# A diffusion-transformer block on one core: order of the max rows, the x load and its statistics, and attention-value products in blocks of four units with six probability buffers

### What does this kernel compute?

```python
def _L0_cond_ref(x, c, ...):
    ada = silu(c) @ W_ada + b_ada
    shift_msa, scale_msa, gate_msa, shift_mlp, scale_mlp, gate_mlp = split(ada, 6, axis=-1)
    h = layernorm(x) * (1.0 + scale_msa) + shift_msa        # EPS = 1e-6
    qkv = (h @ W_qkv + b_qkv).reshape(b, l, 3, H, D)
    q, k, v = qkv[:, :, 0], qkv[:, :, 1], qkv[:, :, 2]
    scores = einsum('blhd,bmhd->bhlm', q * D ** -0.5, k)
    o = einsum('bhlm,bmhd->blhd', softmax(scores), v).reshape(b, l, c)
    x = x + gate_msa * (o @ W_proj + b_proj)
    h = layernorm(x) * (1.0 + scale_mlp) + shift_mlp
    x = x + gate_mlp * (gelu(h @ W_fc1 + b_fc1) @ W_fc2 + b_fc2)
    return x
```

### What was edited?

In `mrow` the first of the three rows is issued as soon as ScalarE has written it, the others as their parts are written. The x of entry b + 2 is loaded into `xs` during the MLP of entry b (that of entry 1 at the start), behind the `mrow` of the next entry's pass 0 and the store of the first half of the output; its statistics stand in VectorE's list in the steps k = 13 to 16 (those of entry 1 in the first attention). The store of the second half and the load of `x1` move behind the next entry's `mrow` of pass 1. The products with V come in two blocks of two units and seven of four, each two units after the last exponential that it reads, and the probabilities rotate through six buffers, two of them over `oH` and `oL`. The multiplication by the MLP gate is made for each tile by itself. Other moves are seen in the diff.

```diff
@@ -87,7 +87,9 @@
         hAH, hAL, hAR = sb("hAH", [P, KC, L], f32r), sb("hAL", [P, KC, L], f32r), sb("hAR", [P, L], f32r)
         hMH, hML, hMR = sb("hMH", [P, KC, L], f32r), sb("hML", [P, KC, L], f32r), sb("hMR", [P, L], f32r)
 
+        o_at = nc.sbuf_base
         oH, oL = sb("oH", [P, NG, HL], f32r), sb("oL", [P, NG, HL], f32r)
+        PrX = nc.alloc_sbuf_tensor_at("PrX", [P, 2, 2, L], f32, offset=o_at)
         o_hi, o_lo, o_rest = sb("o_hi", [P, KC, HL], f32r), sb("o_lo", [P, KC, HL], f32r), sb("o_rest", [P, HL], f32r)
         oN = sb("oN", [P, HT, 3 * P], f32)
         oS = sb("oS", [P, L], f32)
...
...
@@ -177,7 +179,7 @@
 
         EARLY = 4
         LATE = [(g, n) for g in (2, 3) for n in range(EARLY if g == 2 else 0, N1)]
-        LATE_IN_UNIT = [2, 1, 1, 2, 2, 2, 1, 1] + [2, 2, 2, 2, 1, 1, 2, 2] + [1, 1]
+        LATE_IN_UNIT = [2, 1, 1, 2, 2, 2, 1, 1] + [2, 2, 2, 2, 1, 2, 1, 1] + [2, 1]
         LATE_AT = [LATE[sum(LATE_IN_UNIT[:u]):sum(LATE_IN_UNIT[:u + 1])] for u in range(NG * U)]
         assert sum(LATE_IN_UNIT) == len(LATE)
 
@@ -196,6 +198,16 @@
         def row_slots(k):
             return SLOT_OF.get(k, (0, 1, 2))
 
+        SLOT = [Pr[:, i, :, :] for i in range(4)] + [PrX[:, i, :, :] for i in range(2)]
+        BLOCKS = [range(0, 2), range(2, 4)] + [range(i, i + TT) for i in range(TT, NG * U, TT)]
+        NB = len(BLOCKS)
+
+        def block_of(i):
+            return next(k for k, r in enumerate(BLOCKS) if i in r)
+
+        def blocks_at(i):
+            return [k for k, r in enumerate(BLOCKS) if r[-1] + 2 == i]
+
         def first_batch(b):
             return isinstance(b, int) and b == 0
 
@@ -223,11 +235,14 @@
 
         def mrow(sp, b, p):
 
-            sp.wait_ge(mstep, 3 * (NG * b + p + 1))
-            h0 = p % 2 * 2 * G
-            for q in range(HT):
-                t0 = (p // 2 * HT + q) * P
-                for j in range(3):
+            i, h0 = NG * b + p, p % 2 * 2 * G
+            for j in range(3):
+                if j == 0:
+                    sp.wait_ge(m0, i + 1)
+                else:
+                    sp.wait_ge(mstep, 3 * i + j + 1)
+                for q in range(HT):
+                    t0 = (p // 2 * HT + q) * P
                     sp.dma_start(QS[MROW + j:MROW + j + 1, h0:h0 + 2 * G, t0:t0 + P],
                                  mr[q * 2 * G:(q + 1) * 2 * G, p % 2, j, :]).then_inc(d_mrow[p % 2], 16)
 
@@ -283,28 +298,37 @@
                 sp.dma_start(QS[i * D:(i + 1) * D, hs, :], part(j, q0)).then_inc(d_stk[g], 16)
                 sp.dma_start(KS[i * D:(i + 1) * D, hs, :], part(k, k0)).then_inc(d_stk[g], 16)
 
+        def load_xs(sp, b):
+
+            sp.wait_ge(t1, 3 * b)
+            if b > 1:
+                sp.wait_ge(t2, 4 * (b - 1))
+            sp.wait_ge(v_init, 1)
+            sp.dma_start(xs[:, :, 0:C], x[b].rearrange("(t p) c -> p t c", p=P)).then_inc(d_x, 16)
+
+        def store(sp, b, q):
+            sp.wait_ge(yt, 2 * b + q + 1)
+            sp.wait_ge(v_init, 1)
+            sp.dma_start(out[b, q * 2 * P:(q + 1) * 2 * P, :].rearrange("(t p) c -> p t c", p=P),
+                         x1[:, 2 * q:2 * q + 2, :]).then_inc(d_out, 16)
+
         def body(sp, b, more):
             mrow(sp, b, 1)
-            if more:
-                sp.wait_ge(yd, 2 * b + 1)
-                sp.wait_ge(t1, 3 * b + 3)
-                sp.wait_ge(v_init, 1)
-                sp.dma_start(xs[:, :, 0:C], x[b + 1].rearrange("(t p) c -> p t c", p=P)).then_inc(d_x, 16)
+            if b > 0:
+                store(sp, b - 1, 1)
+                sp.wait_ge(d_out, 16 * 2 * b)
+                load_x1(sp, b)
             for g in (2, 3):
                 mrow(sp, b, g)
             if more:
                 front(sp, b + 1)
                 mrow(sp, b + 1, 0)
-            for i in range(2):
-                sp.wait_ge(yt, 2 * b + i + 1)
-                sp.wait_ge(v_init, 1)
-                sp.dma_start(out[b, i * 2 * P:(i + 1) * 2 * P, :].rearrange("(t p) c -> p t c", p=P),
-                             x1[:, 2 * i:2 * i + 2, :]).then_inc(d_out, 16)
+            store(sp, b, 0)
+            if b + 2 < B:
+                load_xs(sp, b + 2)
             if more:
+                sp.wait_ge(yd, 2 * b + 4)
                 load_gate(sp, b + 1)
-                sp.wait_ge(d_out, 16 * 2 * (b + 1))
-                sp.wait_ge(v_init, 1)
-                load_x1(sp, b + 1)
 
         @block.sync
         def _(sp):
@@ -355,9 +379,11 @@
             load_gate(sp, 0)
             mrow(sp, 0, 0)
             load_x1(sp, 0)
+            load_xs(sp, 1)
             for b in range(B - 1):
                 body(sp, b, True)
             body(sp, B - 1, False)
+            store(sp, B - 1, 1)
             sp.wait_ge(d_out, 16 * 2 * B)
 
 
@@ -466,21 +492,22 @@
                               QS[0:MROW + 3, g * G + j, half_of(p // 2)], start=True, stop=True)
             i.then_inc(p2, 1)
 
-        def values(b, p, k):
-            pe = nc.tensor
+        def values(b, k):
+            pe, units = nc.tensor, BLOCKS[k]
+            p = units[0] // U
             if k == 0:
-                if p == 0:
-                    pe.wait_ge(mxd, N1 * (NG * b + 2) + EARLY + 3)
-                    pe.wait_ge(vf, TT * (b + 1))
-                else:
-                    pe.wait_ge(osd, NG * b + p)
-            pe.wait_ge(ex, U * (NG * b + p) + 2 * k + 2)
-            for u in (2 * k, 2 * k + 1):
+                pe.wait_ge(mxd, N1 * (NG * b + 2) + EARLY + 3)
+                pe.wait_ge(vf, TT * (b + 1))
+            elif units[0] % U == 0:
+                pe.wait_ge(osd, NG * b + p)
+            pe.wait_ge(ex, U * NG * b + units[-1] + 1)
+            for i in units:
+                u = i % U
                 g, kb = p % 2 * 2 + u // TT, u % TT
                 for j in range(G):
-                    i = pe.matmul(Cb[32 * j:32 * j + 32, half_of(u // TT)], V[:, kb, g * G + j, :],
-                                  Pr[:, u % 4, j // 2, half_of(j % 2)], start=(kb == 0), stop=(kb == TT - 1))
-            i.then_inc(av, 1)
+                    m = pe.matmul(Cb[32 * j:32 * j + 32, half_of(u // TT)], V[:, kb, g * G + j, :],
+                                  SLOT[i % len(SLOT)][:, j // 2, half_of(j % 2)], start=(kb == 0), stop=(kb == TT - 1))
+            m.then_inc(av, 1)
 
         def to_tokens(b, p):
 
@@ -594,20 +621,22 @@
                     if (p, u) == (2, 2):
                         pe.wait_ge(om, NG * b + 1)
                         max_rows(b, 3)
-                    if u == 1 and p > 0:
-                        values(b, p - 1, TT - 1)
+                    if u < 3:
+                        for k in blocks_at(p * U + u):
+                            values(b, k)
                     if u == 4 and p > 0:
                         to_tokens(b, p - 1)
                     if (p, u) == (2, 6):
                         to_channels(b, 0, more)
                     if (p, u) == (3, 1):
                         project(b, 0)
-                    if u in (3, 5, 7):
-                        values(b, p, (u - 3) // 2)
+                    if u >= 3:
+                        for k in blocks_at(p * U + u):
+                            values(b, k)
             if more:
                 qk_tile(b + 1, QKT - 1)
             norm_chunks(b, 0)
-            values(b, NG - 1, TT - 1)
+            values(b, NB - 1)
             if more:
                 v_front(b + 1, 0)
             to_tokens(b, NG - 1)
@@ -689,6 +718,8 @@
                               start=(m == 0 and j == 0), stop=(m == FM - 1 and j == 2))
             if t == 1:
                 i.then_inc(f2, 1)
+            elif m == FM - 1:
+                i.then_inc(f2t, 1)
 
         @block.tensor
         def _(pe):
@@ -786,21 +817,20 @@
                 if isinstance(b, int) and b == 0:
                     act.wait_ge(v_wq, 6)
                 else:
-                    act.wait_ge(av, TT * NG * b)
+                    act.wait_ge(av, NB * b)
             act.activation(V[:, t, :, 0:D], v_bank(b, t)[:, 0:C].rearrange("p (h d) -> p h d", h=H), ACT.Copy).then_inc(vf, 1)
 
         def exps(b, g, u):
             act = nc.scalar
             act.wait_ge(p2, U * (NG * b + g) + u + 1)
-            if u >= 4:
-                act.wait_ge(av, TT * (NG * b + g) + u // 2 - 1)
-            elif g > 0:
-                act.wait_ge(av, TT * (NG * b + g) + u // 2 - 1)
-            act.activation(Pr[:, u % 4, :, :], BB[u % 2][:, :, :], ACT.Exp, scale=SCALE).then_inc(ex, 1)
+            i = U * g + u
+            if i >= len(SLOT):
+                act.wait_ge(av, NB * b + block_of(i - len(SLOT)) + 1)
+            act.activation(SLOT[i % len(SLOT)], BB[u % 2][:, :, :], ACT.Exp, scale=SCALE).then_inc(ex, 1)
 
         def take(b, g):
             act = nc.scalar
-            act.wait_ge(av, TT * (NG * b + g + 1))
+            act.wait_ge(av, NB * b + block_of(U * (g + 1) - 1) + 1)
             if g > 0 or not (isinstance(b, int) and b == 0):
```

(61 more changed lines are left out.)

### Where does the old version spend its time?

One profiled execution on the slowest core, in us unless ns is written; L12 is line 12 of the kernel. 1 busy time (PEld: TensorE's weight loads), 2 busy tenths in 40 slices (PEclk: granted clock), 3 DMA queues, 4 the chain that ended last, 5 costly groups with the idle time before them and its releaser, 6 DMA issues.

```text
span 485.3 us, 8976 instructions
## 1 busy us (share of the span) xinstructions
PE 430.5 (89%) x3365; PEld 305.4 (63%) x3365; DVE 333.6 (69%) x647; ACT 258.3 (53%) x426; POOL 137.6 (28%) x163
## 2 busy tenths in 40 slices
PE   1986488889999997899999997999999997987996
PEld 0455014456699883466699873467799863555996
DVE  3896687776578876775678875866688884545631
ACT  1121015777745355687745365696744365776553
POOL 1456012222311623231311614132302524001143
PEclk9997657999999999899999998999999998999999
DMA  8975640101356004101554005002553012000000
GB/s 236 245 241 168 154 116 13 51 1 34 100 159 152 1 27 110 40 2 34 140 147 122 2 27 147 2 2 65 155 144 80 3 57 67 3 3 1 1 24 26
DMA packets 35904, 37.66 MB, mean 78 GB/s; under 512 B 4602, under 2 KB 34001, under 8 KB 35861
## 3 DMA queue, kind: packets, MB, share of 16 engines
q1 hardware_dynamic: 35861, 37.08, 28.2%
HBM read 27.37 MB, written 9.45 MB: 76 GB/s over the span
## 4 chain that ended last, share of the span: by engine, by line
PE 59%; DVE 18%; DMA 7%; SPq 6%; issue 5%; POOL 2%; ACT 2%; POOLq 0%; DVEq 0%; ACTq 0%
PE B L688 10%; PE Cb L481 8%; PE A L435 8%; PE B L465 7%; DVE mx L1009 5%; PE A L369 5%; SPq L231 3%; PE Db L665 3%; PE Cb L665 3%; DMA QS<-mr 2%; PE Db L669 2%; PE Cb L669 2%; DMA out<-x 1%; PE B L543 1%; DMA Pr<-in_w_ada 1%
## 5 line engine op out<-in xcount | busy, mean ns | idle before, releaser
L1009 DVE TENSOR_REDUCE mx<-A 128x1 f32<-128x512 f32 x212 | 137.3, 687 | 42.3 <-PE A L435 42.2
L799 ACT ACTIVATE Pr<-B 128x1024 f32<-128x1024 f32 x128 | 128.1, 1022 | 69.4 <-PE B L465 68.8
L465 PE MATMUL B<-QS,KS 111*128 111x256 bf16 x512 | 78.7, 279 | 11.3 <-DMA QS<-mr 10.0
L435 PE MATMUL A<-KS,QS 108*128 108x512 bf16 x212 | 82.3, 395 | 6.2 <-DVE mx L1009 3.8
L465 PEld LDWEIGHTS B<-QS,KS 111*128 111x128 bf16 x512 | 47.0, 99 | 40.4 <-issue 12.1
L481 PE MATMUL Cb<-Pr,V 128*32 128x256 f32 x1024 | 71.0, 396 | 0.0
L688 PE MATMUL B<-W2H,oH 128*128 128x288 f32 x144 | 53.7, 373 | 0.2 <-POOL oL L1333 0.2
L481 PEld LDWEIGHTS Cb<-Pr,V 128*32 128x32 f32 x1024 | 27.3, 111 | 27.0 <-issue 12.8
L1288 POOL TENSOR_TENSOR qk<-FQ,qk 126x512 bf16<-126x512 f32 (+1 forms) x20 | 25.9, 1297 | 60.0 <-DVE qk L1002 56.8
L688 PE MATMUL B<-W2H,oL 128*128 128x288 f32 x144 | 42.5, 295 | 0.0
L688 PE MATMUL B<-W2L,oH 128*128 128x288 f32 x144 | 42.4, 295 | 0.0
(11 more groups left out here) (208 smaller groups left out, 895.6 us busy)
## 6 DMA issues: line engine op xcount, KB each, us to landing
QS<-qk_scratch SPq DMA_DIRECT2D x96, 72.0 KB
KS<-qk_scratch SPq DMA_DIRECT2D x96, 72.0 KB
qk_scratch<-qk SPq DMA_DIRECT2D x16, 378.0 KB
xs<-in_x SPq DMA_DIRECT2D x4, 576.0 KB, 3.9
x<-in_x SPq DMA_DIRECT2D x4, 576.0 KB, 4.6
out<-x SPq DMA_DIRECT2D x8, 288.0 KB, 2.2
QS<-mr SPq DMA_DIRECT2D x96, 2.0 KB
Pr<-in_w_ada SPq DMA_DIRECT2D x6, 216.0 KB, 5.5
```

The lines of the kernel that those rows point to most:

```text
L435: pe.matmul((A[n % 2] if bank is None else bank)[:, :], QS[0:QROWS, h, qb * P:(qb + 1) * P], KS[0:QROWS, h, :], start=True, stop=True).the ...
L465: i = pe.matmul(BB[u % 2][:, j // 2, half_of(j % 2)], KS[0:MROW + 3, g * G + j, kb * P:(kb + 1) * P], QS[0:MROW + 3, g * G + j, half_of(p ...
L799: act.activation(Pr[:, u % 4, :, :], BB[u % 2][:, :, :], ACT.Exp, scale=SCALE).then_inc(ex, 1)
L1009: dve.tensor_reduce(mx[:, g % 2, column(n):column(n) + 1], (A[n % 2] if bank is None else bank)[:, :], AX, ALU.max, negate=True).then_inc( ...
```

### How long did it take before?

| what | value |
|---|---|
| median of 3 runs | 487.81 us (486.81 to 488.03) |
| profiled execution: its time, its span | 487.09 us, 485.3 us |
| PE busy | 430.5 us (89%) |
| DVE busy | 333.6 us (69%) |
| ACT busy | 258.3 us (53%) |
| POOL busy | 137.6 us (28%) |
| chain that ended last: PE, DVE, DMA, SPq | 59%, 18%, 7%, 6% |
| PE waits in L465 for `QS<-mr` from 60 us on | 10.0 us in 5 waits, the longest 2.7 us |
| one DVE statistics instruction (L917) | 0.44 us |
| four score products (L465) in the chain, behind others of their kind; behind products with V | 0.44 us; 0.54 us |

### Did it help?

New time over old: 1.0166, so slower.

The changed kernel takes 496.19 us, the median of 4 runs (495.5 to 496.81), beside 487.92 us for the kernel before. The ratio is 1.0166 with a 95% interval of 1.0132 to 1.0200: it is slower, by 8.3 us. The profiled execution took 496.74 us, its span is 495.0 us against 485.3 us.

A forecast was written before the change was run, and what follows sets the result against it. TensorE, busy 89% of the span, was taken to bound the kernel. About 19 us of gains against 20 us lost to a new wait made it 1 us slower, 489 us, with a range of 480 to 496 us.

The forecast's parts named there:

- The new wait: MLP of entries 0 and 1: VectorE and TensorE stand 8 us for the late x load; 20 us lost with lower clock.
- The waits for the max rows at the three boundaries: Entry boundaries, pass 1 score products: new order removes about 8 of 10.0 us of waits, plus 4 us of lower clock.
- Statistics and normalization out of crowded units: Moving this work out of crowded units was to free about 3.5 us in three entries.
- 28 fewer blocks of products with V save 0.1 us each, 3 us: Products with V: 28 fewer blocks were to save 0.1 us each, 3 us.
- The rest of the reordering 1 us: All the reordering not covered by the other terms was to gain 1 us.

### Why was the prediction right and wrong?

The main cause of the slowdown is the load of x queued too late for its reader. The change puts VectorE's statistics of the x of entry b + 2 into step 13 of the MLP, and the load that feeds them behind six small DMAs and a store on SyncE. VectorE stood 6.9 us for it in each of two entries, TensorE 6.7 us behind VectorE, and then ran for some microseconds at 1.2 GHz. With only this load issued ahead of the six DMAs the kernel took 0.977 of the time before instead of 1.017, 19.5 us less; with only this late load and its statistics put into the kernel before, it took 1.053.

**The new wait, forecast at 20 us (two stalls of 8 us and 2 us of lower clock behind each): right.** The place was right (TensorE's third product for the row maxima in MLP step 14, and only the two entries that load), and so was the landing, forecast 13.2 us behind the gate multiplication of step 11 and measured 13.2 us behind it. The stalls were 6.9 us and not 8, since VectorE came to the statistics later than forecast, in part behind an addition that the change had made 1.2 us longer. The two stalls with their lower clock cost 17.6 us in the profiled MLP steps, 8.6 and 9.0 us; the medians gave 19.5 us when the load was issued early. In all the changed kernel lost 20.4 us in the MLP; the other 2.8 us are another thing, named below.

**The waits for the max rows at the three boundaries, forecast to give 8 us and 4 us of clock: right in kind, too small.** With the max rows of pass 1 behind the store again, and the load of x early, the kernel was 3.5% slower (17 us, with an interval of about 3 us each way, and 14.7 us from the end of the MLP to the next one's second half in the profiled executions). Each wait there was 3.4 to 3.8 us, not the 2.4 to 2.7 us of the kernel before; why is not shown.

**Statistics and normalization out of crowded units, forecast to give 3.5 us in three entries: about right as far as measured.** With the statistics of two entries back in the attention the kernel was 4.2 us slower, 4.5 us by the profiled stretches; no run moved the normalization alone.

**"28 fewer blocks of products with V save 0.1 us each, 3 us": this step failed.** The sign was wrong. With blocks of two units and the six buffers kept, the kernel was 1.0% faster (5.0 us by the medians, 2.7 us by the profiled spans). I had counted what TensorE saves at a switch (0.54 against 0.44 us for the next four scores) and not what the others lose while it does nothing but these products: during 1.9 us ScalarE gets no scores, and afterwards TensorE waits for ScalarE and VectorE, 13.2 us in all against 4.8 with blocks of two. By the program more probability buffers cannot help there, because the scores themselves still pass through two PSUM buffers; no run changed the number of either.

**"The rest of the reordering 1 us": this failed too.** The MLP gate multiplied in two instructions instead of one cost 2.5 us, and other moves cost something as well. The two instructions made VectorE's list 0.06 us later, so that an addition of two SBUF operands on GpSimd began just before VectorE's own and not with it, and VectorE's took 1.97 us instead of 0.75. TensorE stood 1.1 us for that in each of three entries.

The sum was forecast as 20 us lost against 19 gained, and 489 us. The loss stood as forecast. With the load early, the changed kernel is only 11.4 us faster than before, not 19: the gains were nearly 8 us too large, which is nearly the whole error and put the 496.2 us just outside the range of 480 to 496. Two errors stand behind these 8 us and partly cancel. The kernel with the load issued early and the max rows late holds all the other moves (statistics, blocks, the rest): they were forecast to gain 7.5 us, and it was 5.5 us slower than the kernel before. The early rows in turn gave 17 us and not 12.

Of the 5.5 us the single effects measured (4.2 us gained, and against them 3 to 5 and 2.5 us) explain 1 to 3 us. The other 2 to 4 us are not explained: each effect has an interval of 1.5 us or more, they may act on each other, and no run took alone the two more probability buffers, the max rows issued part by part, or the max products, normalizations and additions to x that the change moved between units.

### What carries over to other kernels?

A reader placed early in an in-order engine's list turns a late DMA into a stall of everything behind it, so check for each moved reader when the queue that issues its load gets to it, not only how long the load takes. When one engine's work is gathered into larger blocks, add up what its consumers go without for the length of the block, and how many PSUM buffers they can be served from afterwards. Two elementwise instructions with SBUF operands on VectorE and GpSimd should not be left to meet by chance on the path: which one pays can turn on 0.06 us.

### What did the runs show of the hardware?

An addition of 128x576 on VectorE and one of the same size on GpSimd, both with operands in SBUF, never ran at full speed together. When both began in the same hundredth of a microsecond, VectorE's took 0.75 us and GpSimd's 2.03; when GpSimd's began 0.06 us ahead, it took 1.41 us and VectorE's 1.97, which is 1.22 us more than alone. One kept its speed, and the other was longer by most of the first one's length. The Trainium skill, "GPSIMD Engine Reference", section "Specifications", says that the SBUF interfaces are shared with VectorE, with contention for instructions with two SBUF inputs; the trace agrees. The cost here was 1.2 us on VectorE where GpSimd began first, and 0.6 us on GpSimd where both began together; in neither case did the other instruction slow down.

The granted clock went to 0.50 (1.2 GHz) while TensorE stood for 6.7 us. It also went down after waits of 2.4 to 3.8 us at the boundaries (0.86 over 12 us, with 0.50 from 196 to 198 us, behind the 2.74 us of the kernel before), and stayed at 1.00 over the 12 us in which the changed kernel passes the same place with waits of at most 0.7 us.
